# Decoder layer on eight cores: head maxima from 32-row products, the second sequence's last stage by channel halves, its residual added in PSUM, and ten warm-up products

## The chip, the cores and the metric

One Trainium2 chip, all 8 cores. Each core works on two sequences of its own, with the same weights, and nothing is exchanged. The metric is the device time of the slowest core, in microseconds.

## The reference

Post-norm decoder layer, 16 sequences of 100 tokens, 256 channels, float32:

```python
x = _layernorm(x + attn(x))          # 8 heads of 32; per query only the scores >= the 10th largest
x = _layernorm(x + xattn(x, ctx))    # 16 heads of 16 over 361 context tokens, plain softmax
x = _layernorm(x + ffn(x))           # sigmoid(xr@Wr.T) * (relu(xk@Wk.T)**2 @ Wv.T)
# attn also mixes its output with a block-diagonal product of itself (Wd), by a gate from mean(x)
# xk = muk*x + (1-muk)*x_prev, xr = mur*x + (1-mur)*x_prev; x_prev is x shifted by one token
# layernorm: (x - mean) / sqrt(var + 1e-5)
```

## The kernel before, in words

Each engine has one instruction list written out by hand, and semaphores (`..._ps` for a finished product, `..._ok` for a finished copy) tie the lists together. An engine works its list in order, so an operation that waits holds everything behind it. The two sequences (b = 0 and 1) are interleaved in every list. PSUM is one tensor `ps` of eight banks.

**Start.** `warm_up` (L587) issues WARM = 6 products of 128x512 bf16 on zeros. `project_qk(0)` and `project_qk(1)` (L610, together 16 matmuls of 128x200) wait for the first weight loads. Self attention follows: `scores1` (L624), then on VectorE `top8`, `without_top8`, `next8` (L1076) and `dropped` (L1084) for two sequences with two halves each, `scores_turned` (L689, 32-row products of four heads), `drop_keys` (L696), an exponential, `values1` (L706), `inverse1`/`attended1`, `turn_a1`, `distil`, `mix1`, `out1`, `residual1`, and the layer norm. This is `stats`, `mean_var`, `add_eps` on VectorE, `inv_std` on GpSimd (L318, a power) and `norm` (L1046) on VectorE, which writes `xn`.

**Cross attention.** Keys are kept as a high part `kh` (rounded to fp32r) and a low part `kl` (GpSimd, L307). Queries are masked for even and odd heads of a pair (`mask_q2`) and split into `qh` and `ql`. `select` (L762) stacks high and low query parts over 96 rows, `evac_stack` copies them to `qstack`, and SyncE stacks the keys in `kstack` by 24 DMAs. Row 96 of the stack takes minus the row's maximum. Per sequence:
- `scores_max(b, h)`, h = 0..15 (L779): queries x keys over the 96 stacked rows, 362 columns, into one of three banks; `head_max` (L1122, VectorE) reduces each to a maximum.
- `max_row(b, g)` (L793) turns four heads' maxima, `evac_mrow` writes them to the stack.
- `scores2(b, u)`, u = 0..11 (L813): two products of 256 columns, keys as outputs; `exp2` (L462) on ScalarE.
- `values2(b, u)` (L828): four heads in four column groups of 32.
- `evac_oT` (L467), `turn_out` (L840), `inverse2`, `attended2`, `turn_a2` (L846), `evac_aT2` (L473), `out2` (L852), `residual2` (L1144), layer norm.

`project_v2` (L677) makes the values of the context in three parts; `keep_early`, `keep_maxed` and `keep_warm` are single 512-column products on zeros, of which the list uses `keep_early` once and `keep_maxed` (L603) twice.

**Last stage.** `turn_norm` (L738), `evac_x2T`, `shift` (L1148), `shifted` for xk and xr (L1155), `mix_k` (L860), `relu_k`, `square`, `mix_r` (L869), `tanh_r`, `mix_out` (L877), `receive`, `residual3`, layer norm, store. The product of maxima before, and the list around it:

```python
pe.matmul(ps[0:S, MAX[(H2 * b + h) % len(MAX)], 0:SCR], qstack[b][0:TOP, g, t * S:(t + 1) * S],
          kstack[b][0:TOP, g, 0:SCR], start=True, stop=True).then_inc(max_ps[b], 1)
```

## Time and profile before

| | |
|---|---|
| median of 3 runs | 87.84 us (87.77 to 88.87) |
| the profiled execution | 88.13 us |
| its slowest core, from the first to the last instruction | 86.3 us (core 0) |
| spans of the eight cores | 81.5 to 86.3 us |
| PE, DVE, ACT, POOL busy on core 0 | 71.3, 52.5, 39.6, 26.7 us |

What lies around the span is 1.8 us. PE is TensorE, PEld its weight load, DVE VectorE, ACT ScalarE, POOL GpSimd. A PE duration includes its pipeline, so durations of neighbours overlap; the pace is read from starts, or from the chain of waits, where each piece stands with what it adds. The column PEclk is the granted clock of TensorE as a share of 2.4 GHz.

### The profile page before, as it was taken

Reading aid. Unit: us, or ns where it says so; the run is one execution under the profiler, and the core shown is the slowest. Engines: PE = TensorE matmul, PEld = TensorE weight load, DVE = VectorE, ACT = ScalarE, POOL = GpSimd, SP = SyncE. Lnnn points to the kernel's source line nnn. Section 1 sums busy time; section 2 is a strip of 40 time slices with the busy share of each in tenths; the row PEclk is TensorE's granted clock in tenths of the full one; section 3 lists DMA queues with packets and bytes.
Section 4 is the critical chain, followed back from the end, with each engine's and each line's share of the span. In section 5 each row is a group of like instructions: output and inputs, shape, how many; then the busy total and the mean of one; then the engine's idle time right before and its main releaser. Section 6 shows DMA issues by size and latency. Waiting matters only on the chain.

```text
span 86.3 us, 1766 instructions; the slowest of 8 cores (81.5 to 86.3 us)
## 1 busy us (share of the span) xinstructions
PE 71.3 (83%) x607; PEld 54.0 (62%) x609; DVE 52.5 (61%) x187; ACT 39.6 (46%) x96; POOL 26.7 (31%) x48
## 2 busy tenths in 40 slices
PE   4808995799999999899969999999979965789600
PEld 2108974456879686467858798878958843646200
DVE  5800115999999225654699979885740447549660
ACT  0320115400842490189534599786888724142200
POOL 7999970220730041814792300000000020100220
PEclk9999999858999999999999999999999999999996
DMA  1879999950000004655366600000000000000011
GB/s 6 189 155 297 300 294 291 312 247 4 0 8 0 0 0 104 150 135 131 86 147 154 135 0 0 8 0 0 0 8 0 0 8 4 0 0 0 0 47 47
DMA packets 5233, 7.05 MB, mean 82 GB/s; under 512 B 792, under 2 KB 4128, under 8 KB 5096
## 3 DMA queue, kind: packets, MB, share of 16 engines
q1 hardware_dynamic: 4408, 6.60, 28.3%
q10 hardware_dynamic: 816, 0.34, 2.2%
q8 instruction: 5, 0.08, 0.5%
q14 instruction: 4, 0.03, 0.1%
HBM read 4.51 MB, written 0.20 MB: 55 GB/s over the span
## 4 chain that ended last, share of the span: by engine, by line
PE 57%; issue 11%; DVE 9%; ACT 8%; DMA 7%; POOL 4%; POOLq 1%; ACTq 0%; DVEq 0%
PE ps L813 7%; DMA w<-in_wpack 7%; PE ps L610 7%; PE ps L779 7%; PE ps L828 6%; PE ps L660 4%; PE ps L677 4%; DVE xn L1046 4%; PE ps L632 3%; PE ps L852 2%; PE ps L747 2%; POOL rstd L318 2%; PE ps L793 2%; PE ps L706 2%; PE ps L762 2%
## 5 line engine op out<-in xcount | busy, mean ns | idle before, releaser
L1122 DVE TENSOR_REDUCE m<-ps 100x1 fp32r<-100x361 f32 x32 | 15.2, 527 | 3.2 <-PE ps L779 3.0
L318 POOL TENSOR_TENSOR rstd<-var,mhalf 100x1 f32<-100x1 f32 x6 | 3.3, 553 | 36.9 <-DVE var L1042 36.9
L462 ACT ACTIVATE pe<-ps 121x400 f32<-121x400 f32 x24 | 11.1, 502 | 2.7 <-PE ps L813 2.4
L813 PE MATMUL ps<-qstack,kstack 128*121 128x256 f32 x48 | 9.9, 299 | 0.5 <-ACT pe L462 0.5
L779 PE MATMUL ps<-kstack,qstack 96*100 96x362 f32 x32 | 9.9, 365 | 0.0
L813 PEld LDWEIGHTS ps<-qstack,kstack 128*121 128x121 f32 x48 | 7.6, 183 | 1.4 <-ACT pe L462 0.8
L610 PE MATMUL ps<-xT_sb,w 128*128 128x200 f32 x16 | 5.7, 551 | 3.0 <-DMA w<-in_wpack 3.0
L610 PEld LDWEIGHTS ps<-xT_sb,w 128*128 128x128 f32 x16 | 5.2, 334 | 3.9 <-DMA w<-in_wpack 3.9
L660 PE MATMUL ps<-ctx,w 128*128 128x361 f32 x16 | 7.1, 563 | 0.0
L1046 DVE TENSOR_SCALAR xn<-y,mv,rstd 100x256 f32<-100x256 f32 x6 | 4.4, 734 | 4.0 <-POOL rstd L318 4.0
L307 POOL TENSOR_TENSOR kl<-kt,kh 128x361 fp32r<-128x361 f32 x4 | 3.8, 961 | 6.8 <-ACT kh L399 6.8
L677 PE MATMUL ps<-w,ctx 128*121 128x256 f32 (+1 forms) x24 | 5.7, 382 | 0.1
L1052 DVE TENSOR_SCALAR k<-ps,vec 128x200 f32<-128x200 f32 x2 | 0.8, 425 | 7.9 <-PE ps L610 7.9
L828 PE MATMUL ps<-pe,vx 121*32 121x100 f32 x192 | 5.6, 253 | 0.0
L779 PEld LDWEIGHTS ps<-kstack,qstack 96*100 96x100 f32 x32 | 4.9, 166 | 0.9 <-DVE m L1122 0.3
L251 POOL MEMSET kstack<- 32x2888 f32 x2 | 5.0, 2504 | 0.3 <-POOLq L1302 0.3
L677 PEld LDWEIGHTS ps<-w,ctx 128*121 128x121 f32 (+1 forms) x24 | 4.3, 183 | 0.8 <-issue 0.2
L828 PEld LDWEIGHTS ps<-pe,vx 121*32 121x32 f32 x192 | 4.0, 109 | 0.9
L451 ACT ACTIVATE qstack<-ps 1x400 fp32r<-1x400 f32 x8 | 3.9, 492 | 0.9 <-PE ps L793 0.8
L1084 DVE TENSOR_SCALAR drop<-s,top,lift 100x100 fp32r<-100x100 f32 x16 | 4.1, 326 | 0.1
L1144 DVE TENSOR_TENSOR y<-ps,xres 100x256 f32<-100x256 f32 x2 | 0.9, 426 | 5.1 <-PE ps L852 5.1
L1064 DVE MATCH_REPLACE8 rest<-top,s 100x100 f32<-100x100 f32 x16 | 3.8, 247 | 0.0
(124 smaller groups left out, 142.4 us busy)
## 6 DMA issues: line engine op xcount, KB each, us to landing
kstack<-kh SPq DMA_DIRECT2D x16, 90.2 KB, 2.1
w<-in_wpack SPq DMA_DIRECT2D x5, 256.0 KB, 7.6
w<-in_wpack SPq DMA_DIRECT2D x1, 1280.0 KB, 11.1
ctx<-in_ctxT SPq DMA_DIRECT2D x2, 361.0 KB, 8.2
kstack<-kl SPq DMA_DIRECT2D x8, 90.2 KB, 2.2
w<-in_wpack ACTq DMA_DIRECT2D x1, 256.0 KB, 5.7
xT_sb<-in_xT SPq DMA_DIRECT2D x1, 200.0 KB, 2.9
x_sb<-in_x SPq DMA_DIRECT2D x1, 200.0 KB
```

Source lines behind the costliest of these rows:

```text
L251: pool.memset(kstack[b][TOP:P, :, 0:SC].bitcast(F32), 1.0).then_inc(stack_ok, 1)
L318: pool.tensor_tensor(rstd[k][b][:], var[k][b][:], mhalf[:], ALU.pow).then_inc(ln[k][b], 1)
L462: act.activation(pe2[:, (UNITS * b + u) % SLOTS], scores[:, :, 0:2 * S], ACT.Exp, scale=SCALE2).then_inc(exp_ok[b], 1)
L610: last = pe.matmul(ps[:, QK1[n][c], 0:NB * S], W[n][:, i, c * P:(c + 1) * P], xT_sb[:, i].rearrange("p b s -> p (b s)"), start=(i == 0), s ...
L660: mm = pe.matmul(ps[:, K2[u], 0:SC], W["k2"][:, i, u * P:(u + 1) * P], ctx[:, b, i], start=(i == 0), stop=(i == C - 1))
L677: mm = pe.matmul(ps[0:n, V2[b][kc // 2], (kc % 2) * D:(kc % 2 + 1) * D], ctx[:, b, i, kc * KEYS:kc * KEYS + n], W["v2"][:, i], start=(i == 0),
L779: pe.matmul(ps[0:S, MAX[(H2 * b + h) % len(MAX)], 0:SCR], qstack[b][0:TOP, g, t * S:(t + 1) * S], kstack[b][0:TOP, g, 0:SCR], start=True, ...
L813: last = pe.matmul(ps[0:KEYS, EXPS[u % 2], i * QW:(i + 1) * QW], kstack[b][:, 2 * g + i, kc * KEYS:(kc + 1) * KEYS], qstack[b][:, 2 * g + ...
L828: last = pe.matmul(ps[VW2 * j:VW2 * (j + 1), OUT2, g * S:(g + 1) * S], vx[b][:, kc, H4 * g + j], pe2[:, (UNITS * b + u) % SLOTS, j // 2, ( ...
L1046: dve.tensor_scalar(xn[k][b][:], y[k][b][:], mv[k][b][:, 0:1], rstd[k][b][:], ALU.subtract, ALU.mult).then_inc(ln[k][b], 1)
L1084: dve.tensor_scalar(drop[b][:, h], s1[b][:, h], top2[b][:, h, TOPK - 9:TOPK - 8], lift[b][:, h:h + 1], ALU.is_lt, ALU.add).then_inc(drop_o ...
L1122: dve.tensor_reduce(m2[b][:, h:h + 1], ps[0:S, MAX[(H2 * b + h) % len(MAX)], 0:SC], AX.X, ALU.max).then_inc(max_ok[b], 1)
```

## The change

- WARM goes from 6 to 10.
- The maxima are taken of `qh` x `kh` alone, over the 32 rows of the head pair's own place (row group j = g mod 4), instead of the 96 stacked rows. They wait for `qh`, `kh` and a free bank (for the first three, for the copy out of that bank), and no longer for `kstack`. Columns stay at 362.
- In cross attention's end the steps `evac_oT`, `turn_out`, `inverse2`, `attended2`, `turn_a2`, `evac_aT2`, `out2` take one channel half each. The second sequence's two halves have banks of their own, and its first half waits for six of the twelve `values2` only.
- Second sequence: `open_y2` puts the residual into PSUM (identity x `xres`), `out2` adds to it, `stats_y2` and `norm_y2` read PSUM; `residual2` is for the first sequence only. `turn_x2`, `own_share` (ScalarE, mu times x from PSUM), `add_before` (VectorE, adds the shifted share), `mix_k_part`, `relu_part`, `square_part` and `mix_out_part` replace the whole-tile steps.
- All five lists are reordered. GpSimd takes `low_keys(0, 0)` and `(0, 1)` behind `inv_std(0, 0)`. VectorE takes `inverse1(0)` and `attended1(0)` ahead of `next8(1, 1)` and `dropped(1, 1)`, and `norm(0, 2)` behind the second sequence's `add_eps`. On TensorE all of `project_k2(1, 1)` stands ahead of `out1(1)`, `project_v2(1, 1)` comes behind `turn_norm(1, 0)`, and the maxima come in 16 groups of one to three; `keep_early` and `keep_maxed` are no longer used, `keep_warm` is, once.

The diff, cut to its core (constants, GpSimd's and ScalarE's lists, the functions, TensorE's list up to the last stage, VectorE's list):

```diff
 COPY = (0, 32, 64)
 TOP = 96
-WARM = 6
+WARM = 10
...
         EXPS = (3, 4)
         MROW = 5
-        OUT2 = 6
-        MISC = (7, 3)
-        RK = (7, 0)
-        FF = (7, 1)
+        OUT2 = ((6, 6), (6, 2))
+        MISC = 7
+        O2 = ((7, 7), (5, 3))
+        Y2 = (7, 0)
+        KF = ((7, 7), (6, 7))
...
+            scaled_ident()
             gate_sigmoid()
-            scaled_ident()
+            token_bias(0)
+            selectors()
+            gate_bias()
             distil_less_one()
-            gate_bias()
-            selectors()
-            token_bias(0)
+            inv_std(0, 0)
             low_keys(0, 0)
-            inv_std(0, 0)
+            low_keys(0, 1)
+            residual(0)
             token_bias(1)
-            low_keys(0, 1)
             low_queries(0, 0)
...
             evac_v1()
-            exp1(0, 0)
             evac_v2(0, 0)
-            load_tables()
             evac_v2(0, 1)
             exp1(0, 1)
+            evac_aT1(0)
             exp1(1, 0)
-            evac_aT1(0)
             mix_constant(0)
-            high_k2(0, 0)
+            exp1(1, 1)
             high_k2(0, 1)
-            exp1(1, 1)
...
+            def own_share(dst, mu, n, c):
+
+                act.wait_ge(aT2_ps[1], C + c + 1)
+                if n > 1:
+                    act.wait_ge(shift_ok[1], c + 1)
+                act.activation(dst[1][:, c], ps[:, O2[1][c], 0:S], ACT.Copy, scale=v(f"{mu}_{c}")).then_inc(share_ok, 1)
...
+            def relu_part(c):
+                act.wait_ge(mix_ps[1], c + 1)
+                act.activation(kr2[:, c], ps[:, KF[1][c], 0:S], ACT.Relu).then_inc(kr_ok[1], 1)
...
-            evac_aT2(0)
+            evac_aT2(0, 0)
+            evac_aT2(0, 1)
             for n in range(8, 12):
                 exp2(1, n)
-            evac_oT(1)
-            evac_x2T(0)
-            evac_aT2(1)
-            relu_k(0)
+            evac_oT(1, 0)
+            evac_oT(1, 1)
+            evac_x2T()
+            evac_aT2(1, 0)
+            evac_aT2(1, 1)
+            relu_k()
+            square()
             tanh_r(0)
-            square(0)
-            evac_x2T(1)
-            relu_k(1)
-            square(1)
+            own_share(xk, "muk", 1, 0)
+            own_share(xk, "muk", 1, 1)
+            own_share(xr, "mur", 3, 0)
+            own_share(xr, "mur", 3, 1)
+            relu_part(0)
+            relu_part(1)
             tanh_r(1)
 
         @block.tensor
@@ -592,15 +615,15 @@
...
             def scores_max(b, h):
                 g, t = divmod(h, 2)
+                c, j = divmod(g, PC)
+                r = slice(PAIR * j, PAIR * (j + 1))
+                if h % (H2 // C) == 0:
+                    pe.wait_ge(qh_ok[b], c + 1)
                 if h == 0:
-                    pe.wait_ge(qstack_ok[b], PC)
-                    pe.wait_ge(kstack_in[b], 16 * len(COPY) * PC)
-                    pe.wait_ge(stack_ok, 5 * NB)
+                    pe.wait_ge(kh_ok[b], C)
+                    pe.wait_ge(stack_ok, 5 * NB + 1)
                 if h >= len(MAX):
                     pe.wait_ge(max_ok[b], h - len(MAX) + 1)
                 elif b > 0:
                     pe.wait_ge(max_ok[b - 1], H2 + h - len(MAX) + 1)
                 else:
                     pe.wait_ge(qstack_ok[0], h + 1)
-                pe.matmul(ps[0:S, MAX[(H2 * b + h) % len(MAX)], 0:SCR], qstack[b][0:TOP, g, t * S:(t + 1) * S], kstack[b][0:TOP, g, 0:SCR], start=True, stop=True
+                pe.matmul(ps[0:S, MAX[(H2 * b + h) % len(MAX)], 0:SCR], qh[b][r, c, t], kh[b][r, c], start=True, stop=True
                           ).then_inc(max_ps[b], 1)
...
+                        pe.wait_ge(oT_ok[b - 1], C)
                     else:
                         pe.wait_ge(qstack_ok[NB - 1], PC)
+                if b > 0 and u == UNITS // 2:
+                    pe.wait_ge(max_ok[b], H2 - 2)
...
+            def open_y2():
+
+                pe.wait_ge(xres_ok[1], 1)
+                pe.wait_ge(max_ok[1], H2 - 1)
+                pe.matmul(ps[0:S, Y2[1], 0:D], ident[0:S, 0:S], xres[1][:], start=True, stop=False)
+
+            def out2(b, c):
...
+                pe.wait_ge(ln[1][1], 6)
+                pe.transpose(ps[:, O2[1][c], 0:S], xn[1][1][:, c * P:(c + 1) * P], ident[0:S, 0:S]).then_inc(aT2_ps[1], 1)
+
...
+            def mix_k_part(i):
+                pe.wait_ge(shift_ok[1], i + 1)
+                if i == 0:
+                    pe.wait_ge(kr_ok[0], 1)
+                    pe.wait_ge(oT_ok[1], 1)
+                for c in range(C):
+                    last = pe.matmul(ps[:, KF[1][c], 0:S], W["k"][:, i, c * P:(c + 1) * P], xk[1][:, i],
+                                     start=(i == 0), stop=(i == C - 1))
+                    if i == C - 1:
+                        last.then_inc(mix_ps[1], 1)
 
...
+            def mix_out_part(i):
+                pe.wait_ge(shift_ok[1], 2 * C + i + 1)
+                mm = pe.matmul(ps[0:S, FF[1], 0:D], ka[1][:, i], W["v"][:, i], start=(i == 0), stop=(i == C - 1))
+                if i == C - 1:
+                    mm.then_inc(mix_ps[1], 1)
 
...
             distil(1)
+            project_k2(1, 1, 0)
             project_k2(1, 1, 1)
             out1(1)
             select(0, 0)
             select(0, 1)
             select(0, 2)
             select(0, 3)
+            scores_max(0, 0)
+            scores_max(0, 1)
             project_v2(1, 0)
+            turn_norm(1, 0, MISC1[1], 256, aT1_ps)
+            for n in range(2, 5):
+                scores_max(0, n)
+            project_q2(1)
+            scores_max(0, 5)
+            scores_max(0, 6)
             project_v2(1, 1)
-            scores_max(0, 0)
-            turn_norm(1, 0, MISC1[1], 256, aT1_ps)
-            scores_max(0, 1)
-            keep_early()
-            scores_max(0, 2)
-            scores_max(0, 3)
-            project_q2(1)
-            scores_max(0, 4)
-            scores_max(0, 5)
             project_v2(1, 2)
-            scores_max(0, 6)
             scores_max(0, 7)
-            max_row(0, 0)
             scores_max(0, 8)
-            scores_max(0, 9)
             select(1, 0)
             select(1, 1)
+            max_row(0, 0)
+            scores_max(0, 9)
             scores_max(0, 10)
-            max_row(0, 1)
+            select(1, 2)
+            select(1, 3)
             scores_max(0, 11)
             scores_max(0, 12)
+            max_row(0, 1)
             scores2(0, 0)
-            select(1, 2)
             scores2(0, 1)
-            select(1, 3)
-            for n in range(13, 16):
-                scores_max(0, n)
-                scores_max(0, n)
+            scores_max(0, 13)
+            scores_max(0, 14)
+            max_row(0, 2)
+            keep_warm()
             scores2(0, 2)
-            max_row(0, 2)
+            scores_max(0, 15)
+            scores_max(1, 0)
             values2(0, 0)
-            scores_max(1, 0)
             scores2(0, 3)
+            scores2(0, 4)
             scores_max(1, 1)
-            scores2(0, 4)
+            scores_max(1, 2)
             max_row(0, 3)
-            scores_max(1, 2)
+            values2(0, 1)
+            values2(0, 2)
             scores2(0, 5)
+            scores2(0, 6)
             scores_max(1, 3)
             scores_max(1, 4)
-            scores2(0, 6)
-            for n in range(1, 4):
-                values2(0, n)
+            values2(0, 3)
+            values2(0, 4)
+            scores2(0, 7)
             scores_max(1, 5)
             scores_max(1, 6)
-            scores2(0, 7)
+            max_row(1, 0)
+            values2(0, 5)
+            scores2(0, 8)
+            scores2(0, 9)
             scores_max(1, 7)
-            scores2(0, 8)
-            values2(0, 4)
-            values2(0, 5)
-            max_row(1, 0)
             scores_max(1, 8)
-            scores2(0, 9)
+            values2(0, 6)
+            values2(0, 7)
+            scores2(0, 10)
+            scores2(0, 11)
             scores_max(1, 9)
             scores_max(1, 10)
             max_row(1, 1)
-            scores2(0, 10)
+            for n in range(8, 11):
+                values2(0, n)
             scores_max(1, 11)
-            scores2(0, 11)
-            for n in range(6, 12):
-                values2(0, n)
+            scores_max(1, 12)
             scores2(1, 0)
-            scores_max(1, 12)
             scores2(1, 1)
+            values2(0, 11)
             max_row(1, 2)
-            scores_max(1, 13)
+            for n in range(13, 16):
+                scores_max(1, n)
             scores2(1, 2)
-            scores_max(1, 14)
-            scores_max(1, 15)
             scores2(1, 3)
-            turn_out(0)
+            turn_out(0, 0)
+            turn_out(0, 1)
             scores2(1, 4)
             scores2(1, 5)
+            values2(1, 0)
+            values2(1, 1)
             max_row(1, 3)
-            for n in range(0, 3):
-                values2(1, n)
+            values2(1, 2)
             scores2(1, 6)
             scores2(1, 7)
-            turn_a2(0)
+            turn_a2(0, 0)
+            turn_a2(0, 1)
             for n in range(3, 6):
                 values2(1, n)
             scores2(1, 8)
             scores2(1, 9)
-            out2(0)
+            out2(0, 0)
+            out2(0, 1)
             scores2(1, 10)
             scores2(1, 11)
             for n in range(6, 12):
                 values2(1, n)
-            turn_out(1)
-            keep_maxed()
-            turn_norm(0, 1, MISC[0], 0, aT2_ps)
-            keep_maxed()
-            turn_a2(1)
-            out2(1)
-            mix_k(0)
+            turn_out(1, 0)
+            turn_out(1, 1)
+            turn_norm(0, 1, MISC, 0, aT2_ps)
+            turn_a2(1, 0)
+            turn_a2(1, 1)
+            open_y2()
+            out2(1, 0)
+            out2(1, 1)
+            mix_k()
             mix_r(0)
-            turn_norm(1, 1, MISC[1], 0, aT2_ps)
-            mix_out(0)
-            mix_k(1)
+            turn_x2(0)
+            turn_x2(1)
+            mix_out()
+            mix_k_part(0)
+            mix_k_part(1)
             mix_r(1)
-            mix_out(1)
+            mix_out_part(0)
+            mix_out_part(1)
 
         @block.vector
...
+                dve.wait_ge(y2_ps[1], 1)
+                dve.bn_stats(st[1][1][:], ps[0:S, Y2[1], 0:D]).then_inc(ln[1][1], 2)
+
...
+            def add_before(dst, k, n, c):
+                dve.wait_ge(share_ok, n + c)
+                dve.scalar_tensor_tensor(dst[1][:, c, 1:S], ps[:, O2[1][c], 0:S - 1], before[:, k + c:k + c + 1],
+                                         dst[1][:, c, 1:S], ALU.mult, ALU.add).then_inc(shift_ok[1], 1)
...
+            next8(0, 0)
+            round_ident()
+            dropped(0, 0)
             top8(1, 0)
-            next8(0, 0)
-            dropped(0, 0)
+            top8(1, 1)
+            lifted_max(1, 0)
             without_top8(0, 1)
             next8(0, 1)
+            lifted_max(0, 1)
             dropped(0, 1)
-            top8(1, 1)
             without_top8(1, 0)
-            lifted_max(1, 0)
-            lifted_max(1, 1)
+            next8(1, 0)
+            dropped(1, 0)
             without_top8(1, 1)
-            next8(1, 0)
-            next8(1, 1)
-            dropped(1, 0)
-            dropped(1, 1)
-            round_ident()
...
+            inverse2(1, 0)
+            attended2(1, 0)
+            inverse2(1, 1)
+            attended2(1, 1)
+            shift()
+            shifted(xk, C)
+            shifted(xr, 0)
+            stats_y2()
             mean_var(1, 1)
             add_eps(1, 1)
-            norm(1, 1)
-            shift(1)
-            shifted(1, xk, C)
-            shifted(1, xr, 0)
+            norm_y2()
+            add_before(xk, C, 1, 0)
+            add_before(xk, C, 1, 1)
+            add_before(xr, 0, 3, 0)
+            add_before(xr, 0, 3, 1)
             receive(0)
+            square_part(0)
             residual3(0)
+            square_part(1)
             stats(0, 2)
             mean_var(0, 2)
             add_eps(0, 2)
-            norm(0, 2)
             receive(1)
             residual3(1)
             stats(1, 2)
             mean_var(1, 2)
             add_eps(1, 2)
+            norm(0, 2)
             norm(1, 2)
 
 
```

## Rows read from the trace of the kernel before

**Rows 1.** Spans and granted clock by core, core 0 and core 4.
```profile
core 0: 86.3 us, clock 0.971
...
core 4: 85.8 us, clock 0.988
```

**Rows 2.** Timelines (start, length, instruction, [idle <- releaser]): core 0 twice, cores 1, 2, 4.
```profile
1.18 2.74 PE L587 MATMUL ps<-warm 128*128 128x512 bf16 x6 [1.18 <-DVE warm L1169]
...
6.90 5.70 PE L610 MATMUL ps<-xT_sb,w 128*128 128x200 f32 x16 [2.98 <-DMA w<-in_wpack]
...
5.39 2.97 PE L610 MATMUL ps<-xT_sb,w 128*128 128x200 f32 x16 [1.47 <-DMA w<-in_wpack]
...
6.97 4.65 PE L610 MATMUL ps<-xT_sb,w 128*128 128x200 f32 x16 [3.06 <-DMA w<-in_wpack]
...
7.47 5.21 PE L610 MATMUL ps<-xT_sb,w 128*128 128x200 f32 x16 [3.55 <-DMA w<-in_wpack]
```

**Rows 3.** Windows of core 2: stretch, length, busy time by engine, granted clock, DMA.
```profile
3.90:7.20 3.30, 0.24 (x2) 0.23 (x2) 0.43 (x1) 0.79 (x1) 3.30 (x2) 1.00 0.77 191
7.40:10.60 3.20, 3.20 (x12) 3.19 (x11) 0.42 (x1) 0.43 (x1) 3.14 (x12) 0.50 1.03 294
```

**Rows 4.** Window of core 0 from the first maxima to the last values.
```profile
44.00:69.50 25.50, 24.92 (x335) 20.93 (x336) 17.53 (x40) 19.35 (x44) 2.65 (x5) 1.00 0.15 33
```

**Rows 5.** Groups by line: maxima and their reductions, count, busy, mean, idle before.
```profile
L1122 DVE TENSOR_REDUCE m<-ps 100x1 fp32r<-100x361 f32 x32 | 15.2, 527 | 3.2 <-PE ps L779 3.0
```

**Rows 6.** Chain of waits, core 0: start, what the piece adds, engine, line, count.
```profile
25.91 0.69 PE ps L706 x8
26.60 0.36 PE ps L689 x8
26.96 0.82 PE ps L706 x8
...
46.37 0.86 PE ps L677 x4
...
49.70 0.37 PE ps L779 x2
...
52.20 0.31 PE ps L828 x8
...
54.76 0.65 PE ps L828 x24
55.42 0.51 PE ps L779 x2
```

**Rows 7.** Timeline of core 0: VectorE's last selections, and its norms beside GpSimd.
```profile
24.62 1.40 DVE L1076 MAX8 top<-rest 100x8 f32<-100x100 f32 x8
...
25.94 2.01 DVE L1084 TENSOR_SCALAR drop<-s,top,lift 100x100 fp32r<-100x100 f32 x8
...
34.81 0.81 DVE L1046 TENSOR_SCALAR xn<-y,mv,rstd 100x256 f32<-100x256 f32 x1 [0.68 <-POOL rstd L318]
...
41.99 1.85 POOL L307 TENSOR_TENSOR kl<-kt,kh 128x361 fp32r<-128x361 f32 x2
42.05 1.94 DVE L1046 TENSOR_SCALAR xn<-y,mv,rstd 100x256 f32<-100x256 f32 x1 [0.67 <-POOL rstd L318]
```

**Rows 8.** Timeline of core 0: the second sequence from its last values on.
```profile
69.58 0.50 ACT L467 ACTIVATE oT<-ps 128x400 f32<-128x400 f32 x1 [0.53 <-PE ps L828]
...
70.14 0.65 PE L840 MATMUL ps<-ident,oT 128*100 128x128 f32 x4 [0.62 <-ACT oT L467]
...
72.65 1.11 PE L852 MATMUL ps<-w,aT 128*100 128x256 f32 x4 [0.67 <-ACT aT L473]
...
73.80 0.43 DVE L1144 TENSOR_TENSOR y<-ps,xres 100x256 f32<-100x256 f32 x1 [0.79 <-PE ps L852]
...
75.75 0.41 DVE L1046 TENSOR_SCALAR xn<-y,mv,rstd 100x256 f32<-100x256 f32 x1 [0.66 <-POOL rstd L318]
...
78.17 1.14 PE L860 MATMUL ps<-xk,w 128*128 128x100 f32 x8
```

More of the change, by code:

```diff
@@ L338, in _ @@
             low_keys(1, 1)
-            residual(0)
             residual(1)
@@ L872, in mix_out @@
[L872 to L875 removed]
+                mm.then_inc(r_ps[b], 1)
+            def mix_out():
+                pe.wait_ge(kr_ok[0], 2)
+                pe.wait_ge(exp_ok[1], UNITS)
                 for i in range(C):
[L877 removed]
+                    last = pe.matmul(ps[0:S, FF[0], 0:D], ka[0][:, i], W["v"][:, i], start=(i == 0),
@@ L1153, in shifted, with residual2, shift @@
+            def residual2():
+                dve.wait_ge(y2_ps[0], 1)
+                dve.wait_ge(xres_ok[0], 1)
+                dve.tensor_tensor(y[1][0][:], ps[0:S, MISC, D:2 * D], xres[0][:], ALU.add).then_inc(ln[1][0], 1)
+            def shift():
+                dve.wait_ge(aT2_ok[0], C + 1)
+                dve.tensor_tensor(dx[:], x2T[:, :, 0:S], x2T[:, :, 1:1 + S], ALU.subtract).then_inc(shift_ok[0], 1)
+            def shifted(dst, k):
+                dve.wait_ge(shift_ok[0], 1)
                 dve.wait_ge(const_ok, 5)
@@ L1217, in _ @@
             norm(1, 0)
-            for n in range(0, 4):
+            for n in range(0, 5):
                 head_max(0, n)
             mask_q2(1)
-            for n in range(4, 16):
+            for n in range(5, 16):
                 head_max(0, n)
```

265 lines of the change are left out of this document (133 added, 132 removed).

## The prediction, made before the changed kernel ran

> **What bounds the kernel now.** I read the cores' view first. The eight spans differ by almost 5 us, and the slowest two, cores 0 and 4, set the metric [rows 1]. Where do they lose it? The cores' timelines of the start answer: from the end of `project_qk` to the end of the core there are 73.7 us on core 0 (86.3 - 12.6) and 73.1 on core 4 (85.8 - 12.7), so the spread is made before that point [rows 1, 2]. Two things make it: the first weights land between 5.4 and 7.5 us, and the same 16 matmuls take 2.97 us on core 1, 5.70 on core 0, 5.21 on core 4 and 4.65 on core 2 [rows 2]. That is 0.186 us each on core 1 and 0.356 on core 0, the full and the half clock. So the slowest core is one whose weights come late and whose clock rises late.
>
> Then the window from the first maxima to the last values: TensorE is busy 24.92 of 25.5 us, VectorE 17.5, ScalarE 19.4 [rows 4]. TensorE bounds this stage; VectorE's reductions of the maxima (32, 15.2 us busy) wait 3.2 us for products [rows 5]. Ahead of that stage VectorE's selections and the layer norms set the pace. Behind it, from 69.51 us, one sequence's chain hops from engine to engine, and each step counts at its full length [rows 8].
>
> **Ten warm-up products.** Six take 2.74 us of a busy PE from 1.18 us, and a product at the half clock starts every 0.43 us, so ten end near 5.45 us instead of 3.75 [rows 2]. The earliest arrival shown is 5.39, so nothing late is held up. The gap to the weights shrinks: core 4's from 3.55 to about 2.0 us, core 0's from 2.98 to about 1.45. Core 1 shows the gain: its gap was 1.47 us and its projections ran at the full clock from the start [rows 2]. Core 2 shows the loss: its granted clock stands at 1.00 (2.4 GHz) while PE is almost idle, and at 0.50 (1.2 GHz) just after the projections begin [rows 3]. If the clock has risen when the ten end and holds over the shorter gap, core 4 ends its projections at 7.47 + 2.97 = 10.44 instead of 12.68, a gain of 2.2 us. If on any of the late cores it hasn't, the slowest core gains nothing. It had risen early on two of the four cores shown, and the slowest of eight counts. I take the middle, **-1.1 us**, bounds 0 and -2.2. That the rest follows rigidly is what the equal 73 us behind it say.
>
> **Self attention, before the maxima.** `inverse1(0)` moves ahead of half of the last eight `next8` and half of the last eight `dropped` (0.70 + 1.00 us), so the first sequence's chain starts 1.7 us earlier [rows 7]. But `low_keys(0, 0)` and `(0, 1)` now stand right behind `inv_std(0, 0)` on GpSimd. The row of before for this arrangement is the second sequence's: two `low_keys` from 41.99 for 1.85 us, and the `norm` beside them takes 1.94 us; the first sequence's norm took 0.81 beside a single operation [rows 7]. So 1.1 us goes back. `project_k2(1, 1, 0)` now stands ahead of `out1(1)`; its two matmuls of 361 columns cost 0.6 us, from four of 256 columns in 0.86 (0.86 x 722 / 1024) [rows 6], and nothing covers them. Queued behind it are `out1(1)`, `select` and all maxima. 1.7 - 1.1 - 0.6: **0**, bounds -1.1 (norm not held up) and +0.3. The earlier `high_k2` and `evac_k2`, `token_bias` and `residual` on ScalarE and GpSimd fill idle time there; uncovered they would cost about one operation each, and they are held by nothing that comes late. `kstack` isn't awaited by the maxima any more, which gives nothing by itself: TensorE was occupied with `project_v2` then. The first maxima still wait for the copies out of banks 0 to 2.
>
> **Maxima as 32-row products.** Same columns, so the product itself keeps its pace, 0.37 / 2 = 0.185 us [rows 6]. What changes is what can run side by side and what a change of array shape costs. Four 32-row products of `scores_turned` in two passes add 0.36 us for eight matmuls, against 0.69 for eight small full-array ones: they overlap [rows 6]. Counted in the new list, 14 neighbouring pairs of maxima lie in different row groups and write different banks. If they overlap wholly that is 14 x 0.185 = -2.6 us; if VectorE's freeing of banks spaces them out, 0. I take -2.6 x 0.9 = -2.3.
>
> Against it: in the stretch from the first maxima to the last values the old list changes array shape 13 times, the new one 47 times (full, 32 rows, 32 columns), so 17 more round trips. The trace prices one: `values2` of one unit adds 0.31 us where three add 0.65, so +0.09 on entering; the two maxima behind adds 0.51 instead of 0.37, +0.14 on leaving: 0.23 together. For 32 rows the `values1` behind `scores_turned` add 0.82 instead of 0.69 and `scores_turned` nearly nothing: 0.13 to 0.15 [rows 6]. 17 x 0.15 = 2.6, at most 17 x 0.23 = 3.9. I take 2.6, by the row that is nearest. The pairs and the changes nearly cancel: +0.3.
>
> The Trainium skill has both sides: TensorE: Matmul & The Clock Gate, Part 3, says tiles in different row groups run concurrently, each a few ns behind the last; TensorEngine Tiling, Key Properties, says that changing the tiling mode drains TensorE. By the first alone the pairs would give their whole 2.6 us and the middle would be that much shorter; the second speaks against this change, and rows 6 show what it costs.
>
> **Order of the middle.** `project_v2(1, 1)` is pushed behind `turn_norm(1, 0)`, into the full stage: +0.86; one maximum is pulled ahead of it: -0.18 [rows 6]. VectorE gets the first three maxima ready-made, and of its 3.2 us of waiting [rows 5] I let 0.8 go as TensorE time no longer lost between groups (bounds 0 and -1.5). Three keep-alive products less and one more: under 0.2 either way. Middle in all: 0.3 + 0.68 - 0.8 = **+0.2 us**, bounds -1.2 (2.6 for the pairs, 17 x 0.13 for the changes, 1.5 for the waits) and +4.6 (3.9 for the changes, nothing for pairs and waits).
>
> **The second sequence's end.** From its last values (69.5) to its norm [rows 8]: half of `oT` is copied while values still run (0.50 to about 0.34, estimate by half the elements and a fixed part): -0.16. Two of four turns: -0.32. Inverse and multiply on a half: -0.2. `out2` is split, and its first half runs while the second half's bias copy does: 1.11 to 0.55, -0.55. `residual2` is gone from the path (0.46 to the next start); the identity product that takes its place runs while TensorE waits for copies; without that cover it costs 0.5. Sum -1.69. Back comes +0.2, since `shift` and four `shifted` of the first sequence now stand directly ahead of `stats_y2` on VectorE: **-1.5**. Behind the norm, 75.75 + 0.41 to 78.17 was 2.0 us. Now a scaled copy and one addition of a half lie between, about 1.0 us; but `mix_out` of the first sequence (1.1 us as `out2`) stands in TensorE's queue ahead of `mix_k_part(0)`, so 1.45 or so. `square_part` and `relu_part` hide under `mix_r(1)`. At the very end `norm(0, 2)` lies beside the last `inv_std`, which may hold it up by 0.2. Net **-0.3**. The stage: **-1.8**, bounds -0.6 and -2.4.
>
> **Sum.** -1.1 + 0.2 - 1.8 = -2.7. 88.13 - 2.7 = 85.4; the profiled execution lies 0.3 above the median of the runs, so **85.1 us**.
>
> **Rivals.**
> (a) *Every late core has its clock by then*: -2.2 instead of -1.1, 84.0 us. For it: core 1. Against: eight cores must all have it.
> (b) *The slowest core's clock rises as late as now, or falls in the gap*: 0, so 86.2 us. For it: core 2's fall [rows 3].
> (c) *GpSimd doesn't hold up the first norm*: 1.1 more, 84.0 us. Against it: rows 7.
> (d) *The halves don't do what they say*: VectorE or TensorE, in the order of their lists, are the late ones, and the end gives only the residual and some copies, -0.6: 86.3 us.
> (e) *Slower*: changes of array shape at 0.23 us, and no overlap of pairs because each maximum waits for its own bank: the middle gets +0.68 + 3.9 - 0 = +4.6, on an engine that has no slack [rows 4]. 88.13 - 1.1 + 4.6 - 1.8 = 89.8, 89.5 by the median. It decides from +2.9 us in the middle. For it: TensorE is full, and maxima are freed every 0.53 us or so. Against: VectorE waits for products now, so banks are often free.
>
> **Chances.** Forecast 0.45, (a) 0.17, (b) 0.17, (c) 0.07, (d) 0.08, (e) 0.06. The range takes in (a) to (d) and the ordinary spread of the middle: 83.2 to 87.0 us. A measurement here tells a change of about 2 %, 86.1 or 89.6 us, from none. Faster by more: forecast, (a), (c) and a quarter of (b) and (d), 0.75; within: 0.19; slower: 0.06, of which (e) is the most part.
>
> **What would show it.** `project_qk` at 3.0 us on all late cores (right) or 5 us on the slowest (wrong). `norm(0, 0)` near 1.9 us. From the first maximum to the last values about 25.7 us; starts of paired maxima a few ns apart, or not. From the last values to the second norm's start 4.7 us instead of 6.2, from its end to `mix_k_part(0)` 1.45 instead of 2.0. Wrong altogether would be a TensorE clock that falls in the last stage, where keep-alive products are gone, or a ScalarE list that waits, since its 19.4 busy us also fill most of the middle.

## The result, and the profile after

The changed kernel took **92.98 us** (median of 4 runs, 92.47 to 94.40), the kernel before, run beside it, 88.03 us (87.77 to 88.87): a ratio of **1.053, interval 1.042 to 1.063**. It is slower by 5 %, where 85.1 us (83.2 to 87.0) was predicted. Medians and ranges are over all runs of a kernel, while ratios are to the kernel before, run beside it, and take only runs near that kernel's fastest in which the cores of one die were not slowed against the other's (two of ten in experiment 1); where no ratio stands, too few such runs were left.

The profiled execution of after took 92.7 us. The cores' view answers to [rows 1].

```profile
core 0: 85.7 us, clock 0.930
core 1: 90.4 us, clock 0.900
core 2: 90.9 us, clock 0.899
...
die 0 (median of its cores): 88.6 us, clock 0.915
die 1 (median of its cores): 88.4 us, clock 0.921
```

The mean granted clock is 0.90 to 0.94 on all eight cores, 0.97 to 0.99 on those of the kernel before ([rows 1] has two of them). Where is it lost? The page's slices of the granted clock, then windows of core 2, the slowest, from 21 us on (columns as in [rows 3]; the clock stands behind the five engines):

```profile
PEclk9999999999955597557997599999999999999997
```

```profile
21.00:25.00 4.00, 2.89 (x29) 2.20 (x29) 3.90 (x24) 0.46 (x2) 0.22 (x1) 0.97 0.02 4
25.00:29.00 4.00, 4.00 (x22) 3.11 (x22) 1.77 (x7) 1.50 (x5) 0.00 (x0) 0.50 0.00 0
...
33.00:37.00 4.00, 3.06 (x16) 2.29 (x16) 2.16 (x3) 1.45 (x5) 2.89 (x4) 0.75 0.64 145
37.00:41.00 4.00, 4.00 (x12) 2.84 (x12) 1.31 (x4) 1.71 (x5) 1.17 (x2) 0.50 0.32 75
...
45.00:49.00 4.00, 3.13 (x18) 1.99 (x17) 3.79 (x8) 0.34 (x2) 1.66 (x3) 0.96 0.63 142
49.00:53.00 4.00, 4.00 (x12) 2.67 (x13) 1.41 (x4) 2.15 (x6) 1.17 (x2) 0.61 0.31 70
```

Three times TensorE falls from 2.4 to 1.2 GHz, and each time the stretch ahead of the fall holds a sparse TensorE: 2.89, 3.06 and 3.13 us busy of 4. The same windows of the same core in the kernel before are at 1.00 throughout, the first of them with 3.88 us busy, the sparsest with 3.34:

```profile
21.00:25.00 4.00, 3.88 (x42) 3.10 (x40) 4.00 (x32) 1.57 (x4) 0.68 (x1) 1.00 0.02 4
...
41.00:45.00 4.00, 3.34 (x23) 2.71 (x22) 3.77 (x7) 1.03 (x3) 2.52 (x4) 1.00 0.65 151
```

What empties TensorE there is shown by its timeline of core 2 (after; start, length, instruction, [idle <- releaser]):

```profile
24.48 0.39 PE L738 MATMUL ps<-ident,a 100*128 100x100 f32 x2 [1.11 <-DVE a L1174]
...
25.23 1.53 PE L683 MATMUL ps<-ctx,w 128*128 128x361 f32 x2
...
33.06 0.85 PE L683 MATMUL ps<-ctx,w 128*128 128x361 f32 x2
34.68 0.39 PE L761 MATMUL ps<-ident,xn 100*128 100x100 f32 x2 [0.76 <-DVE xn L1120]
...
46.15 0.40 PE L761 MATMUL ps<-ident,xn 100*128 100x100 f32 x2 [0.87 <-DVE xn L1120]
```

The three idle places of after are ahead of `turn_a1(0)`, `turn_norm(0, 0)` and `turn_norm(1, 0)`. An idle place alone does not explain a fall: before has one of 0.66 us ahead of its `turn_norm(1, 0)`, in the window with 3.34 us, and keeps 2.4 GHz there:

```profile
42.31 0.39 PE L738 MATMUL ps<-ident,xn 100*128 100x100 f32 x2 [0.66 <-DVE xn L1046]
```

At the first place the list of after now waits for `attended1(0)`; from the third a keep-alive product and `project_v2(1, 1)` were taken. Two matmuls of `project_k2` (L683) take 1.53 us at 25.23, and 0.85 at 33.06: the low clock and the high one.

The other steps, first the projections and the reductions of the maxima (these answer to [rows 2, 5]):

```profile
6.81 2.97 PE L633 MATMUL ps<-xT_sb,w 128*128 128x200 f32 x16 [1.77 <-DMA w<-in_wpack]
```

```profile
L1201 DVE TENSOR_REDUCE m<-ps 100x1 fp32r<-100x361 f32 x32 | 15.4, 528 | 7.0 <-PE ps L805 6.9
```

The chain of waits of core 2 (start, what the piece adds, engine, line; answers to [rows 6]). L805 is `scores_max`, L839 `scores2`, L856 `values2`, L700 `project_v2`:

```profile
48.85 3.54 PE ps L700 x8
...
57.27 0.34 PE ps L805 x2
57.62 0.31 PE ps L856 x8
57.92 0.66 PE ps L839 x4
...
63.18 0.33 PE ps L805
```

And the second sequence's last stage in the timeline of core 2 (answers to [rows 7, 8]):

```profile
32.74 1.74 POOL L313 TENSOR_TENSOR kl<-kt,kh 128x361 fp32r<-128x361 f32 x2
32.80 1.82 DVE L1120 TENSOR_SCALAR xn<-y,mv,rstd 100x256 f32<-100x256 f32 x1 [0.68 <-POOL rstd L324]
...
75.98 0.41 DVE L1120 TENSOR_SCALAR xn<-y,mv,rstd 100x256 f32<-100x256 f32 x1 [0.67 <-POOL rstd L324]
76.31 0.20 DVE L1212 RECIPROCAL rden<-ps 100x8 f32<-100x8 f32 x1
...
77.92 1.03 PE L889 MATMUL ps<-w,aT 128*100 128x256 f32 x4
79.42 0.43 DVE L1108 BATCH_NORM_STATS2 st<-ps 100x6 f32<-100x256 f32 x1 [0.74 <-PE ps L889]
...
80.92 0.55 DVE L1125 TENSOR_SCALAR xn<-ps,mv,rstd 100x256 f32<-100x256 f32 x1 [0.66 <-POOL rstd L324]
...
82.61 1.14 PE L912 MATMUL ps<-xk,w 128*128 128x100 f32 x8
```

**Four stretches.** I cut each core's time at three events of its timeline: the end of `project_qk`, the first `head_max`, the end of the last `values2`. For the slowest core of before that is 12.60 + 31.31 + 25.60 + 16.83 = 86.34 us, for the slowest of after 9.78 + 36.23 + 29.61 + 15.28 = 90.90. So the start gave 2.8 us and the end 1.6; the stretch up to the maxima (the "front") cost 4.9 and the middle 4.0. "Full clock" below means the cores on which the granted clock stood at 1.00 for the whole stretch.

| us | front | middle | end |
|---|---|---|---|
| before | 30.5, full clock | 25.60, full clock | 16.8 to 17.0 |
| after | 31.6 to 36.2, falls | 29.55 to 31.1, falls | 15.2 to 15.4 |
| after + full-array zero products (experiment 1) | 30.1 to 30.3, full clock | 27.97, full clock | 15.3 to 15.4 |
| the same, maxima over 96 rows (experiment 5) | 30.1 to 30.6, full clock | 27.02, full clock (27.5 on one core) | 15.2 to 15.4 |
| before, maxima over 32 rows (experiment 4) | 30.4, full clock | 29.87, full clock (core 5) | 16.8 to 17.0 |
| after's end on before's lists, more zero products (experiment 9) | 30.6, full clock | 25.67, full clock | 15.2 to 15.4 |

### The profile page after: what moved, and what is told of

It reads as the page before. It is cut to its first block, busy times and chain, and to the rows that moved or that the text cites. A ratio compares the mean times of both kernels' runs of the same rounds, so it can differ in the third digit from the quotient of the medians.

```text
span 90.9 us, 1791 instructions; the slowest of 8 cores (85.7 to 90.9 us)
## 1 busy us (share of the span) xinstructions
PE 77.2 (85%) x612; PEld 54.6 (60%) x613; DVE 54.5 (60%) x191; ACT 41.3 (45%) x101; POOL 26.6 (29%) x49
## 4 chain that ended last, share of the span: by engine, by line
PE 40%; issue 26%; DVE 12%; POOL 7%; DMA 6%; ACT 3%; POOLq 1%; ACTq 0%; DVEq 0%
PE ps L839 8%; DMA w<-in_wpack 6%; PE ps L805 6%; PE ps L856 5%; DVE xn L1120 5%; PE ps L700 4%; PE ps L633 3%; POOL rstd L324 3%; PE ps L770 3%; PE ps L819 2%; PE ps L785 2%; PE ps L889 2%; POOL ql L319 1%; ACT s L368 1%; PE ps L647 1%
## 5 line engine op out<-in xcount | busy, mean ns | idle before, releaser
L1201 DVE TENSOR_REDUCE m<-ps 100x1 fp32r<-100x361 f32 x32 | 15.4, 528 | 7.0 <-PE ps L805 6.9
L839 PE MATMUL ps<-qstack,kstack 128*121 128x256 f32 x48 | 9.2, 310 | 0.0
L683 PE MATMUL ps<-ctx,w 128*128 128x361 f32 x16 | 8.7, 657 | 0.0
L839 PEld LDWEIGHTS ps<-qstack,kstack 128*121 128x121 f32 x48 | 6.4, 182 | 1.9 <-issue 1.0
L700 PE MATMUL ps<-w,ctx 128*121 128x256 f32 (+1 forms) x24 | 7.5, 467 | 0.0
L805 PE MATMUL ps<-kh,qh 32*100 32x362 f32 x32 | 7.0, 394 | 0.0
L856 PE MATMUL ps<-pe,vx 121*32 121x100 f32 x192 | 6.4, 255 | 0.0
L700 PEld LDWEIGHTS ps<-w,ctx 128*121 128x121 f32 (+1 forms) x24 | 5.3, 227 | 1.5 <-issue 0.4
L610 PE MATMUL ps<-warm 128*128 128x512 bf16 x10 | 3.9, 564 | 1.2 <-DVE warm L1258 1.2
L856 PEld LDWEIGHTS ps<-pe,vx 121*32 121x32 f32 x192 | 4.0, 109 | 1.5 <-issue 0.5
L805 PEld LDWEIGHTS ps<-kh,qh 32*100 32x100 f32 x32 | 2.9, 158 | 2.9 <-issue 1.0
L633 PE MATMUL ps<-xT_sb,w 128*128 128x200 f32 x16 | 3.0, 339 | 1.8 <-DMA w<-in_wpack 1.8
L683 PEld LDWEIGHTS ps<-ctx,w 128*128 128x128 f32 x16 | 3.7, 262 | 1.0 <-issue 0.5
L450 ACT ACTIVATE qstack<-ps 96x400 fp32r<-96x400 f32 x8 | 3.6, 496 | 1.2 <-PE ps L785 1.2
L633 PEld LDWEIGHTS ps<-xT_sb,w 128*128 128x128 f32 x16 | 2.7, 190 | 2.3 <-DMA w<-in_wpack 2.3
```

Of the source, the lines that this page charges most:

```text
L633: last = pe.matmul(ps[:, QK1[n][c], 0:NB * S], W[n][:, i, c * P:(c + 1) * P], xT_sb[:, i].rearrange("p b s -> p (b s)"), start=(i == 0), s ...
L683: mm = pe.matmul(ps[:, K2[u], 0:SC], W["k2"][:, i, u * P:(u + 1) * P], ctx[:, b, i], start=(i == 0), stop=(i == C - 1))
L700: mm = pe.matmul(ps[0:n, V2[b][kc // 2], (kc % 2) * D:(kc % 2 + 1) * D], ctx[:, b, i, kc * KEYS:kc * KEYS + n], W["v2"][:, i], start=(i == 0),
L805: pe.matmul(ps[0:S, MAX[(H2 * b + h) % len(MAX)], 0:SCR], qh[b][r, c, t], kh[b][r, c], start=True, stop=True).then_inc(max_ps[b], 1)
L839: last = pe.matmul(ps[0:KEYS, EXPS[u % 2], i * QW:(i + 1) * QW], kstack[b][:, 2 * g + i, kc * KEYS:(kc + 1) * KEYS], qstack[b][:, 2 * g + ...
L856: last = pe.matmul(ps[VW2 * j:VW2 * (j + 1), OUT2[b][g // 2], g * S:(g + 1) * S], vx[b][:, kc, H4 * g + j], pe2[:, (UNITS * b + u) % SLOTS ...
```

## The experiments

The theory that I held after the result: the lists of after leave TensorE idle or sparse in three places, and its clock falls there (**clock**). The rivals: the **order** of the lists is longer at any clock; the **32-row products** themselves cost it, by changes of array shape or by not holding the clock.

**1. Zero products in the three idle places.** They do no work of the layer. There are thirteen; `keep_turned` is one such product behind a wait.

```diff
+            def keep_on(bank, n):
+                for _ in range(n):
+                    pe.matmul(ps[:, bank, :], warm[:, 0:P], warm[:], start=True, stop=True)
...
+            keep_on(MISC1[1], 4)
             turn_a1(0)
...
+            keep_on(MAX[1], 5)
             turn_norm(0, 0, MISC1[0], 256, aT1_ps)
...
+            keep_turned()
+            keep_on(MAX[2], 3)
             turn_norm(1, 0, MISC1[1], 256, aT1_ps)
```

> The changed kernel plus zero products of 512 columns in the three places where TensorE idles on cores at the full clock: four ahead of turn_a1(0), five ahead of the first layer norm's turn, four ahead of the second sequence's. They do no work of the layer. Theory 1 (the clock: the new front order leaves TensorE sparse ahead of 24, 34 and 46 us, the granted clock falls to 1.2 GHz and products take twice as long): no fall between 20 and 55 us on most cores, 83 to 86 us, at least 6 us below the changed kernel. Theory 2 (32-row maxima cost through changes of array shape): 92 to 94 us, the falls of the clock are a side effect. Theory 3 (GpSimd's key operations behind the power hold up the norms, and the chain is late by itself): 91 to 94 us.

Measured: 89.26 us (86.66 to 94.29), ratio 0.987 (0.976 to 0.997). In the profiled execution four cores still lost clock ahead of 22 us, and none from there to the last stage. Windows of core 2:

```profile
21.00:25.00 4.00, 3.84 (x36) 2.71 (x36) 3.90 (x24) 0.50 (x1) 0.00 (x0) 1.00 0.01 4
25.00:29.00 4.00, 4.00 (x33) 3.12 (x31) 2.59 (x11) 2.91 (x8) 0.00 (x0) 1.00 0.00 0
...
45.00:49.00 4.00, 4.00 (x30) 2.57 (x28) 2.67 (x6) 3.48 (x10) 0.12 (x1) 1.00 0.25 56
49.00:53.00 4.00, 4.00 (x49) 2.75 (x49) 3.17 (x7) 3.34 (x9) 0.00 (x0) 1.00 0.01 4
```

Thirteen products that compute nothing take the kernel from 5 % slower to about the time of before: the median over all ten runs, 89.26, is still above before's 88.22, and in its fastest runs it is 1 % below. What the early falls cost the slowest core shows in its front, 31.70 us instead of 30.1. So the falls are the main cause. But the middle, at the full clock everywhere, takes 27.97 us, 2.4 more than before: something else is left.

**2. Before's lists up to the first `select`, the rest after's.** All four engines' lists.

> The changed kernel with all four engine lists up to the first select put back in the old order (and the table load with them); maxima, middle, end and ten warm-up products stay. Theory 1: the falls near 24 and 34 us go, one near 43 to 46 us may stay since project_v2(1, 1) is still behind the norm's turn; 85 to 88 us. Theory 2: still 91 to 93 us, since all 32-row maxima stay. Theory 3: GpSimd's order is undone too, so 85 to 88 us as in theory 1, but the clock would not matter: the first norm's length (1.8 us) would be all that is gained per sequence.

Measured: 91.67 us (89.81 to 92.12), no ratio. Seven cores' fronts took 30.4 to 31.0 us, but the middle took 29.6 or more on seven cores, by falls near 42 to 46 us, where `turn_norm(1, 0)` waits. The eighth core had a fall of 10 us from 24.1 on, so that one does not need the new order; falls from 31 to 37 us, which seven cores of after have, stand on none here. With 32-row maxima, the third idle place goes with a fall of its own.

**3. Before with ten warm-up products alone** (`WARM = 10`).

> The kernel before with ten warm-up products and nothing else. Prediction's term: 1.1 us less (86.9), bounds 0 and 2.2. Rival: all late cores at the full clock, 85.8. The after trace shows projections of 2.97 us on its slowest core, which speaks for the lower end.

Measured: 86.99 us (86.53 to 87.27), ratio 0.984 (0.974 to 0.993). It gives 1.2 us by the medians (88.22 to 86.99), 1.4 by the ratio. `project_qk` took 2.9 to 3.0 us on six cores and 4.66 on two, both with late weights. The clock still falls somewhere between 7 and 20 us on seven cores.

**4. Before with 32-row maxima alone.**

```diff
-pe.matmul(ps[...], qstack[b][0:TOP, g, t * S:(t + 1) * S], kstack[b][0:TOP, g, 0:SCR], ...)
+pe.matmul(ps[...], qh[b][r, c, t], kh[b][r, c], ...)    # r: 32 rows, kh padded to SCR
```

> The kernel before with 32-row maxima of the high parts alone; its order of work and its wait for the copies of the queries stay. Theory 1: no fall of the clock, and a time within 1.5 us of before (87 to 89.5). Theory 2: 91 us or more from this edit alone.

Measured: **107.22 us** (106.56 to 107.9), no ratio. The expectation was far off. Windows of core 4, and the reductions of the slowest core, 6:

```profile
34.00:44.00 10.00, 9.14 (x50) 6.76 (x50) 6.17 (x13) 6.02 (x17) 4.85 (x7) 1.00 0.60 138
44.00:54.00 10.00, 10.00 (x34) 5.99 (x33) 5.10 (x11) 4.07 (x9) 1.17 (x2) 0.52 0.17 38
...
64.00:74.00 10.00, 10.00 (x90) 6.61 (x90) 3.40 (x7) 3.52 (x8) 0.00 (x0) 0.50 0.00 0
```

```profile
L1127 DVE TENSOR_REDUCE m<-ps 100x1 fp32r<-100x361 f32 x32 | 16.0, 529 | 20.0 <-PE ps L784 19.9
```

TensorE is busy all the time and yet stays at 1.2 GHz for over 30 us, where before ran the same stage at 1.00 [rows 4]. Only the 32 maxima changed, over 32 rows instead of 96, with their waits; seven of eight cores fell there. Core 5, with the full clock in this stretch, shows the price without the clock: 29.87 against 25.60 us, +4.3 in before's order, where more of them stand alone or beside one of their own row group. Its chain of waits has a lone maximum (L784), two from one row group, and two `scores2` products behind a maximum (L818); below it is the same pair of steps in before, core 0:

```profile
42.74 0.33 PE ps L784
...
43.39 0.50 PE ps L784 x2
...
57.21 0.33 PE ps L784
57.54 0.42 PE ps L818 x2
```

```profile
55.92 0.24 PE ps L813 x2
56.17 0.16 PE ps L779
```

A lone 32-row maximum adds 0.33 us where one over 96 rows adds 0.16, and the two `scores2` products behind it 0.42 instead of 0.24. That is 0.35 us for one round trip of the array shape.

**5. Experiment 1 with maxima over 96 rows** (`qstack`, `kstack` and their waits as in before; `evac_stack(0, 3)` one place earlier).

> x1_keep (three gaps filled with zero products) with the maxima taken over the 96 stacked rows again, so they wait for the stacked keys and queries. If the shape changes of the 32-row form cost TensorE time in the middle (some 16 groups), this is faster than x1_keep by 1 to 2 us, 85 to 86; if the early start that 32 rows allow is worth more, slower, 88 or above.

Measured: 86.00 us (85.61 to 90.36), ratio 0.972 (0.967 to 0.978). The middle takes 27.02 us: in after's order the 32 rows are 0.95 of the 2.4 us, and the order of the lists with 96-row maxima is 1.4. Core 2, its whole middle in the window and then pieces of its chain of waits (L704 is `project_v2`, L860 `values2`, L843 `scores2`), first here, then in experiment 1:

```profile
39.09:66.11 27.02, 26.66 (x339) 21.06 (x341) 18.05 (x43) 19.88 (x47) 2.13 (x4) 1.00 0.15 35
```

```profile
41.78 1.73 PE ps L704 x8
...
51.48 0.48 PE ps L860 x16
51.96 0.43 PE ps L843 x2
```

```profile
40.52:68.48 27.96, 27.96 (x340) 19.53 (x341) 18.07 (x43) 20.14 (x48) 2.12 (x4) 1.00 0.14 33
```

```profile
43.34 1.92 PE ps L704 x8
```

**6. After with maxima over 96 rows, no zero products added.**

> The changed kernel with 96-row maxima and no zero products added. Theory 1 in its narrow form (the order of the lists alone makes the clock fall): the falls near 24 and 34 us stay and the time stays within 1.5 us of the changed kernel, 91 to 94. If the 32-row form is what the clock falls on, as x4_before_max32 (107 us) suggests for its middle: no fall after 45 us and 88 to 90 us.

Measured: 90.48 us (89.70 to 94.82), ratio 1.024 (1.013 to 1.034). The falls of the front stay (fronts of 32 to 36 us, on all eight cores a fall that begins between 31 and 35 us); those of the middle are gone on six cores (27.02 us, 28.6 on the other two), though nothing more fills the third idle place. So with 96-row maxima the new order still makes the kernel slower than before, and the 32 rows add another 2.5 us, more than their 0.95, since they go with a low clock too.

**7. Experiment 1 with fourteen warm-up products and `keep_on(QK1["q1"][0], 4)` behind `scores1(0, 0)`.**

> x1_keep with 14 warm-up products instead of 10 and four zero products between the first two score groups of self attention, on a bank that is free there. The falls between 8 and 13 us, which x1_keep still shows on four cores, should go: 84.5 to 86 us, all cores near 82 to 84. If the slowest core is set by the arrival of the weights instead, no change from x1_keep (87).

Measured: **85.77 us** (85.62 to 85.84), ratio 0.972 (0.968 to 0.975). The fronts are 30.1 to 30.7 us, the clock of every core 0.98 or more. This is after's order and its 32-row products; with the clock held the kernel beats the one before. How before would do with the same zero products was not run; with ten warm-up products alone it took 86.99 us (experiment 3).

**8. Experiment 1 with GpSimd's `low_keys(0, 0)` ahead of `inv_std(0, 0)`, `low_keys(0, 1)` behind `residual(0)`.**

> x1_keep with GpSimd's first keys ahead of the first sequence's power and its second keys behind the residual, so no GpSimd operation lies beside the first norm on VectorE. Theory 3: that norm takes 0.4 us instead of 1.8 and 1.0 to 1.4 us come off the span. Otherwise within 0.5 us of x1_keep.

Measured: 89.50 us (87.45 to 89.84), no ratio. The norm, beside nothing on GpSimd (core 2):

```profile
29.93 0.41 DVE L1128 TENSOR_SCALAR xn<-y,mv,rstd 100x256 f32<-100x256 f32 x1 [0.68 <-POOL rstd L324]
```

0.41 us instead of 1.81 (same core, experiment 1). The front gets 0.3 us shorter at most (29.8 to 30.1), not 1.4.

**9. After's last stage on before's lists up to there, maxima over 96 rows, fourteen warm-up products and the four of experiment 7.**

> The parts that paid, together: all four lists of the kernel before up to the second sequence's last stage with 96-row maxima, the changed kernel's last stage, 14 warm-up products, four zero products between the first two score groups. By segments of the earlier traces at the full clock: start to first maximum 30.5, maxima to last values 25.6, end 15.3 us, so 71.4 behind project_qk where before has 73.1 and x7_keep_front 73.6; 83.5 to 84.5 us. If TensorE's clock falls again somewhere, 86 or more.

Measured: 85.82 us (84.55 to 89.89), ratio 0.971 (0.960 to 0.982). Its middle is 25.67 us, so the 2.4 us are wholly after's middle. Three cores lost 1.2 us to a fall near 24 us, and the median missed the 83.5 to 84.5 that were expected.

**10. The same with six warm-up products and without the four: before with the new end alone.**

> The kernel before (six warm-up products, its lists, 96-row maxima) with the changed kernel's last stage alone. Prediction's term: -1.8 us, so 86.2; the traces of the changed kernel give 16.9 to 15.3, -1.6, 86.6. If the halves only pay because of the list ahead of them, no change.

Measured: 86.67 us (86.28 to 87.53), ratio 0.992 (0.981 to 1.002); ends of 15.2 to 15.4 us against 16.8 to 17.0 on every core. The stage gives its 1.6 us; in the whole kernel the interval just reaches no change; falls ahead of 21 us (fronts up to 32.4) stand beside it.

**11. Experiment 1 with its zero products over 32 rows** (`warm[0:PAIR, 0:P], warm[0:PAIR]`; the last four in another bank behind a wait for `mask_q2`, so a little later).

> x1_keep with its thirteen zero products over 32 rows instead of 128, the same columns and starts (the last four on another free bank). If 32-row products hold the clock as full ones do, no fall between 20 and 55 us and about 87 us. If they don't, the falls of the changed kernel come back: 90 to 93 us.

Measured: 93.81 us (93.21 to 95.02), ratio 1.072 (1.056 to 1.087). Windows of core 1, first in experiment 1, then here:

```profile
33.00:39.00 6.00, 5.67 (x32) 3.83 (x31) 3.16 (x8) 3.55 (x11) 3.83 (x6) 1.00 0.63 145
```

```profile
33.00:39.00 6.00, 6.00 (x20) 4.61 (x20) 1.31 (x4) 3.54 (x10) 1.49 (x3) 0.51 0.41 96
```

As many products of as many columns keep TensorE as busy, and on seven of eight cores falls between 32 and 50 us are back; none began near 24 us. Together with experiment 4 this shows that in this kernel 32-row products don't hold the clock as 128-row ones do.

**12. Experiment 9 with another order on GpSimd** (`residual(0)` ahead of `low_queries(0)`, `low_keys(1, 0)` ahead of `inv_std(1, 0)`).

> x9_old_mid_front with GpSimd's list changed so that no key or residual operation lies beside the second sequence's first norm: one low_keys ahead of the power, the other behind the residual. That norm takes 0.4 instead of 1.9 us; TensorE still has project_v2 to do, so 0.5 to 1.0 us less than x9: 83 to 83.5 us.

Measured: 86.05 us (83.98 to 87.54), ratio 0.963 (0.949 to 0.977). Front 30.25 and middle 25.42 at the full clock, 0.6 us together; four cores had a long fall from 23 to 35 us, which stays unexplained, and the 83 to 83.5 us that were expected were missed. Its interval is too wide to rank it against 7 and 9.

## Why the prediction was wrong

**Warm-up, -1.1 us: right in size.** `project_qk` takes 2.9 to 3.2 us on seven of after's eight cores, but 4.66 on core 7, whose weights come late (6.97 us), so "3.0 us on all late cores" was not met; over all cores its latest end went from 12.68 to 11.62 us, -1.1. Experiment 3 measures -1.2 to -1.4 alone. The step said that the rest follows rigidly. That is what failed behind it: in after the front is anything between 31.6 and 36.2 us.

**Self attention, 0: right at the full clock, missing a term.** In experiment 1 the front takes 30.1 us instead of 30.5. The norm was held up to 1.82 us as forecast, but its price of 1.1 us was too high: experiment 8 gives back 0.3 at most. That other work covers the rest was not tested. What the sum lacked is up to 6.1 us (36.2 - 30.1) of low clock behind `turn_a1(0)` and `turn_norm(0, 0)`. I had priced the queueing of these edits and not what their idle places do to the clock, though [rows 3] show such a fall.

**Maxima as 32-row products, +0.3 us: too low, +0.95.** The overlap is there: in twelve of the 14 pairs the two products start within 4 ns of each other, and the Trainium skill's rule that tiles in different row groups run concurrently (TensorE: Matmul & The Clock Gate, Part 3) agrees with that. But a pair adds 0.34 us to the chain, about what two over 96 rows add (0.33 to 0.37), since a lone 32-row maximum adds 0.33 instead of 0.16. So the overlap pays for entering the shape and for nothing more. The failed term is the change of array shape, priced at 0.15 us a round trip: experiment 4 shows 0.35 for one around a lone maximum, and about 0.19 of that falls on the full-array step behind, also behind a pair. Eight products of `project_v2` behind two maxima add 1.92 us in experiment 1 and 1.73 in experiment 5. Over the whole middle TensorE is busy 1.30 us more there (27.96 against 26.66), of which 0.36 fill what was idle: the +0.95. The Trainium skill's sentence that changing the tiling mode drains TensorE (TensorEngine Tiling, Key Properties) agrees with both the lone product's 0.33 us and the longer step behind.

**Order of the middle, -0.1 us (+0.68 - 0.8): wrong, +1.4.** `project_v2` came in behind `turn_norm(1, 0)`, as costed: eight products there in experiment 5, four in before. The 0.8 us of waiting that was to be saved was not there to save: TensorE was idle for only 0.6 us of before's middle [rows 4], is idle for 0.36 in experiment 5, and is busier by 1.7 us (26.66 against 24.92). Of these 0.68 is the forecast `project_v2` less one maximum. The rest, about 1.06, fits more changes of array shape, which no run changed alone, and which the prediction counted and booked to the 32 rows: the new list has 11 groups of `values2` where before has 7, and two `scores2` products behind such a group add 0.43 us (experiment 5) where two behind a 96-row maximum add 0.24. An estimate from these rows: four groups more at 0.19 for the step behind and 0.14 for the group itself (0.31 for one unit, 0.65 for three [rows 6]) are 1.3 us, somewhat more than the rest.

**Clock in the middle, not in the sum: 1.6 to 3.1 us** (29.55 to 31.1 against 27.97). The prediction looked for a falling clock only at the start and in the last stage, and named the keep-alive products less as "under 0.2 either way". Two things bear on these falls: the unfilled place ahead of `turn_norm(1, 0)`, from which one of them and `project_v2(1, 1)` went, and the 32-row maxima. Filling the place removes the falls on all cores (experiment 1), 96-row maxima on six of eight (experiment 6), and 32-row maxima alone, with before's keep-alive product and `project_v2` in place, bring worse ones (experiment 4).

**The end, -1.8 us: right, -1.6**, with two offsetting misses. From last values to the norm's start 5.3 us instead of 6.2 (4.7 was forecast): the second sequence's inverse at 76.31 stands behind the first sequence's norm in VectorE's list, which was rival (d) in part. From the norm's start to `mix_k_part(0)` 1.7 instead of 2.4, more than forecast. The clock held in this stage until TensorE's work was nearly over; that warning was put in the wrong place.

**The rivals.** (e) gave the right sign and a time of 89.5. Its costly changes of array shape are real, and the pairs gave almost nothing though they did overlap; but at the full clock the middle lost 2.4 us, not 4.6, and the other half of the loss is the clock, which (e) did not have. Experiment 4's core 5, with before's order, comes to (e)'s size, +4.3. (b) named a fall, at the start alone. (c) was refuted by the 1.82 us. What happened most, falls of the clock behind sparse places between 20 and 52 us, was none of them. The failed steps are "Middle in all +0.2" (+2.4 at the full clock, by changes of array shape at up to 0.35 us and by the moved `project_v2`) and the sum's silence on the clock between 20 and 52 us (up to 6.1 us in the front, 1.6 to 3.1 in the middle).

**The account.** On the slowest core of after, front and middle: -0.4 by order and +6.1 by the clock, less 0.8 for the fall in before's own front (31.31 against 30.5), give the +4.9; +1.4 by order, +0.95 by 32 rows and +1.6 by the clock give the +4.0. With -2.8 at the start and -1.6 at the end that is +4.5, and the spans differ by 90.9 - 86.3 = 4.6.

**What stays open.** Which idle place does how much: the three were filled together. A fall that begins between 31 and 37 us, at the second place, goes with the new order: it stands on seven cores of after, eight of experiment 6, seven of experiment 11, and on none of any profiled execution with before's lists there. One that begins between 23 and 25 us, at the first place, does not: after has it on three cores, experiment 6 on two, but with before's lists experiments 2, 9 and 12 have it too, on one, three and four cores, and before and experiments 3, 4 and 10 on none. Why is not known. Open too is whether fewer zero products would do.

## What to carry to other kernels

Before an order of TensorE's list is changed, list the places where TensorE will be sparse and who filled them so far, and put a fall of the granted clock (here 1.6 to 6 us a stretch) into the sum as a term of its own. Products over few rows don't stand in for full-array ones as a filler: a handful of 128-row products of zeros ahead of each wait, which run while TensorE would idle, with more of them at the start, turned a loss of 5 % into a gain of 3 % (experiment 7). Count the changes of array shape in a new order and price both ends of each: of the overlap of row-group pairs nothing was left here once they were paid. What paid in this change were the warm-up (-1.2 to -1.4 us) and the last stage (-1.6); at the full clock the reordered middle with its 32-row maxima cost 2.4 and the front gave back 0.4.
